# Third and fourth stage sequence by sequence

### What does this kernel compute?

```python
x = x + _layernorm(_L0_attn_ref(_layernorm(x, axis=-1), ...), axis=-1)
x = x + _layernorm(_L0_ffn_ref(_layernorm(x, axis=-1), ...), axis=-1)
x = x + _layernorm(_L1_attn_ref(_layernorm(x, axis=-1), L1_attn_w_q, L1_attn_w_k, L1_attn_w_v), axis=-1)
x = x + _layernorm(_L1_ffn_ref(_layernorm(x, axis=-1), L1_ffn_gate, L1_ffn_W1, L1_ffn_b1, L1_ffn_W2, L1_ffn_b2), axis=-1)

def _L1_attn_ref(x, w_q, w_k, w_v):     # causal, one head of 128
    ...
    scores = jnp.where(causal[None, :, :], scores, -jnp.inf)
    a = jax.nn.softmax(scores, axis=-1)
    y = jnp.einsum('bqt,btd->bqd', a, v)

def _L1_ffn_ref(x, gate, W1, b1, W2, b2):   # 16 experts, the best 3 of each row
    raw_gate = jax.nn.softmax(jnp.einsum('btd,de->bte', x, gate), axis=-1)
    _, topk_idx = jax.lax.top_k(raw_gate, TOP_K)
    mask = jax.nn.one_hot(topk_idx, raw_gate.shape[-1], dtype=raw_gate.dtype).sum(axis=2)
    gate_topk = mask * raw_gate
    gate_topk = gate_topk / jnp.maximum(jnp.sum(jnp.abs(gate_topk), axis=-1, keepdims=True), EPS)
    hidden = jax.nn.relu(jnp.einsum('btd,edh->bteh', x, W1) + b1)
    expert_out = jnp.einsum('bteh,ehd->bted', hidden, W2) + b2
    return jnp.einsum('bte,bted->btd', gate_topk, expert_out)
```

### Which lines change?

The third stage prepares only the first sequence ahead of the attention. The other sequences' return to rows, both normalizations and turning stand in program order between the blocks of the sequence before; in the last sequence's place stand the normalizations of sequence 0 for the fourth stage. Where the return to rows copied on ScalarE and transposed, it is now a product of the second stage's result with halves of the identity. The root is a seed on ScalarE (Ln, Exp, Square) and one Newton step on VectorE; the normalized rows are written by ScalarE, the residual is added on GpSimd. Loops over sequences are unrolled. The fourth stage chooses experts sequence by sequence, with the first expert's two groups of that sequence beside it; in the last pair of experts the result is normalized, added and stored by sequence. Not shown: column T of `XA` is cleared in the first stage, semaphores and buffers are renamed, and the store is one for each sequence.

```diff
+class RowNorm:
+    def __init__(self, sb, sem, n):
+        self.st, self.mv = sb("ln_st", [P, n, 6]), sb("ln_mv", [P, n, 2])
+        self.var, self.log, self.seed, self.sq, self.xy, self.r2, self.rstd, self.nmr = (
+            sb("ln_" + k, [P, n]) for k in ("var", "log", "seed", "sq", "xy", "r2", "rstd", "nmr"))
+        self.var_ready, self.seeded, self.rooted, self.written = (
+            sem("ln_var_ready"), sem("ln_seeded"), sem("ln_rooted"), sem("ln_written"))
+    def begin(self, dve, step, src, lo, n, waits=()):
+        for q in range(lo, lo + n):
+            for at, s, c in waits:
+                if at == q - lo:
+                    dve.wait_ge(s, c)
+            ins = dve.bn_stats(self.st[:, q, :], src(q))
+        step(ins)
+        for q in range(lo, lo + n):
+            ins = dve.bn_aggr(self.mv[:, q, :], self.st[:, q, :])
+        step(ins)
+        r = slice(lo, lo + n)
+        dve.tensor_scalar(self.var[:, r], self.mv[:, r, 1], LN_EPS, None, ALU.add).then_inc(self.var_ready, 1)
+    def seeds(self, act, step, k, lo, n):
+        r = slice(lo, lo + n)
+        act.wait_ge(self.var_ready, k + 1)
+        step(act.activation(self.log[:, r], self.var[:, r], ACT.Ln))
+        step(act.activation(self.seed[:, r], self.log[:, r], ACT.Exp, scale=-0.5))
+        act.activation(self.sq[:, r], self.seed[:, r], ACT.Square).then_inc(self.seeded, 1)
+    def end(self, dve, step, k, lo, n):
+        r = slice(lo, lo + n)
+        dve.wait_ge(self.seeded, k + 1)
+        step(dve.tensor_tensor(self.xy[:, r], self.var[:, r], self.sq[:, r], ALU.mult))
+        step(dve.scalar_tensor_tensor(self.r2[:, r], self.xy[:, r], -3.0, self.seed[:, r], ALU.add, ALU.mult))
+        dve.tensor_scalar(self.rstd[:, r], self.r2[:, r], -0.5, None, ALU.mult)
+        step(dve.scalar_tensor_tensor(self.nmr[:, r], self.mv[:, r, 0], 0.5, self.r2[:, r], ALU.mult, ALU.mult))
+        dve.sem_inc(self.rooted, 1)
+    def write(self, act, k, src, dst, lo, n):
+        act.wait_ge(self.rooted, k + 1)
+        for q in range(lo, lo + n):
+            ins = act.activation(dst(q), src(q), ACT.Identity, bias=self.nmr[:, q:q + 1], scale=self.rstd[:, q:q + 1])
+        ins.then_inc(self.written, 1)
...
+            pool.wait_ge(x1_in, 16 * B)
+            for b in range(B + 1):
+                r = slice(owner(b) * NJ, (owner(b) + 1) * NJ)
+                pool.wait_ge(ln.written, 2 * b + 1)
+                pool.tensor_tensor(X2[:, r, :], X2[:, r, :], Y[:, r, :], ALU.add).then_inc(x_added, 1)
...
+            unshift(0, 0)
+            unshift(0, 1)
+            turn(0, 0)
+            turn(0, 1)
+            pe.wait_ge(w_in, 64)
+            for b in range(B):
+                pe.wait_ge(xnT_ready, 2 * b + 2)
+                if b > 0:
+                    pe.wait_ge(exped, b * NJ)
...
+                scores(b, 1)
+                if b + 1 < B:
+                    unshift(b + 1, 0)
+                    unshift(b + 1, 1)
                 for i in range(NJ):
+                    turn_p(b, i)
                     if i + 2 < NJ:
+                        scores(b, i + 2)
+                    pv(b, i)
+                    if i == NJ - 2 and b + 1 < B:
+                        turn(b + 1, 0)
+                if b + 1 < B:
+                    turn(b + 1, 1)
...
+            load_exp_ln(nc, act)
+            y_copy(0, 0)
+            y_copy(0, 1)
+            seeds(0, 0)
+            write(0, 0)
+            seeds(0, 1)
+            write(0, 1)
+            x_copy(0, 0)
+            x_copy(0, 1)
...
+                exp(b, 0)
+                if more:
+                    y_copy(b + 1, 0)
+                exp(b, 1)
+                if more:
+                    y_copy(b + 1, 1)
+                exp(b, 2)
+                seeds(b + 1, 0)
+                exp(b, 3)
+                write(b + 1, 0)
+                exp(b, 4)
+                exp(b, 5)
+                seeds(b + 1, 1)
+                exp(b, 6)
+                write(b + 1, 1)
+                exp(b, 7)
+                if more:
+                    x_copy(b + 1, 0)
+                    x_copy(b + 1, 1)
...
+            begin(0, 0)
+            end(0, 0)
+            begin(0, 1)
+            end(0, 1)
+            dve.wait_ge(w_in, 64)
...
+                    block_of(b, i)
+                    if i == 0:
+                        begin(b + 1, 0)
+                    if i == 2:
+                        end(b + 1, 0)
+                    if i == 4:
+                        begin(b + 1, 1)
+                    if i == 5:
+                        end(b + 1, 1)
...
+            for b in range(B):
+
+                if b > 0:
+                    turn_x(b)
+                    logit(b)
+                up(0, 32, 2 * b)
+                up(0, 32, 2 * b + 1)
+                down(0, 0, 2 * b)
+                down(0, 0, 2 * b + 1)
+                turn_g(b)
+                bias(b)
+            up(0, 32, NG)
+            for k in range(NG, EG):
+                if k + 1 < EG:
+                    up(0, 32, k + 1)
+                down(0, 0, k)
+
+            with pe.Fori(1, NE // 2) as i:
...
             act.wait_ge(b1_ready, 1)
+            for b in range(B):
+                if b + 1 < B:
+                    seeds(b + 1, 0)
+                gate_exp(b)
+                relu(0, 0, 0, 2 * b)
+                if b + 1 < B:
+                    write(b + 1, 0)
+                relu(0, 0, 0, 2 * b + 1)
+                g_copy(b)
+                b_copy(b)
+                if b + 1 < B:
+                    seeds(b + 1, 1)
+                    write(b + 1, 1)
+                    x_copy(b + 1)
+            for k in range(NG, EG):
+                relu(0, 0, 0, k)
+            with act.Fori(1, LASTI) as i:
                 t, t2, e0 = act.snap(i * EG), act.snap(i * (2 * EG)), act.snap(i * 2)
                 for k in range(EG):
+                    relu(t, t2, e0, k)
+
+            t, t2, e0 = LASTI * EG, LASTI * 2 * EG, LASTI * 2
+            for k in range(EG):
+                relu(t, t2, e0, k)
+                b = (k - NG) // 2 - 1
+                if k > NG + 1 and k % 2 == 0:
+                    ln.seeds(act, step, LNY(b), b * NJ, NJ)
+                if k > NG + 1 and k % 2 == 1:
+                    ln.write(act, LNY(b), accs, ys, b * NJ, NJ)
+            b = B - 1
+            ln.seeds(act, step, LNY(b), b * NJ, NJ)
+            ln.write(act, LNY(b), accs, ys, b * NJ, NJ)
...
+            begin(1, 0)
+            for b in range(B):
+                gate_max(b)
+                if b + 1 < B:
+                    end(b + 1, 0)
+                gates(b)
+                if b + 1 < B:
+                    begin(b + 1, 1)
+                    end(b + 1, 1)
+                accumulate(0, 0, 2 * b, True)
+                accumulate(0, 0, 2 * b + 1, True)
+                if b + 2 < B:
+                    begin(b + 2, 0)
+            for k in range(NG, EG):
+                accumulate(0, 0, k)
+            with dve.Fori(1, LASTI) as i:
                 t, e0 = dve.snap(i * EG), dve.snap(i * (2 * NBLK))
                 for k in range(EG):
+                    accumulate(t, e0, k)
+
+            def begin_y(b):
+                ln.begin(dve, step, accs, b * NJ, NJ, ((0, added, NG + LASTI * EG + NG + 2 * b + 2),))
+
+            t, e0 = LASTI * EG, LASTI * 2 * NBLK
+            for k in range(EG):
+                accumulate(t, e0, k)
+                b = (k - NG) // 2
+                if k > NG and k % 2 == 1:
+                    begin_y(b)
+                elif k > NG:
+                    ln.end(dve, step, LNY(b - 1), (b - 1) * NJ, NJ)
+            b = B - 1
+            ln.end(dve, step, LNY(b), b * NJ, NJ)
+            dve.wait_ge(ln.written, LNY(b) + 1)
+            r = slice(b * NJ, (b + 1) * NJ)
+            dve.tensor_tensor(X3[:, r, :], X3[:, r, :], Y[:, r, :], ALU.add).then_inc(y_dve, 1)
```

More of the change, by code:

```diff
@@ L1622, in _, with unshift @@
[L1622 to L1631, removed]
+            def unshift(b, g):
+                if b > 0 and g == 0:
+                    pe.wait_ge(copied, 6 * b)
+                elif b > 0:
+                    pe.wait_ge(y_copied, 2 * b + 1)
+                for u in range(4):
+                    for h in range(2):
+                        t0, c = g * FG + u * P + h, HALF * h
+                        ins = pe.matmul(front(b, g)[:, u * P + c:u * P + c + HALF], XA[:, b, t0:t0 + P], identf[:, c:c + HALF],
+                                        start=True, stop=True)
+                ins.then_inc(unshifted, 1)
@@ L1632, in scores, with turn @@
+            def turn(b, g):
+                pe.wait_ge(ln.written, 2 * b + 2)
+                if b > 0 and g == 1:
+                    pe.wait_ge(xnT_ready, 2 * b + 1)
+                for u in range(4):
+                    ins = pe.transpose(front(b, g)[:, u * P:(u + 1) * P], Y[:, b * NJ + 4 * g + u, :], identf[:, :])
+                ins.then_inc(turned, 1)
+            def scores(b, i):
                 if i < 2:
```

(245 more changed lines are left out.)

253 lines of the change are left out of this document (75 added, 178 removed).

### What did one profiled run look like?

One profiled execution on the slowest core, in us unless ns is written; L12 is line 12 of the kernel. 1 busy time (PEld: TensorE's weight loads), 2 busy tenths in 40 slices (PEclk: granted clock), 3 DMA queues, 4 the chain that ended last, 5 costly groups with the idle time before them and its releaser, 6 DMA issues. The chain is left out here.

```text
span 4487.1 us, 106381 instructions
## 1 busy us (share of the span) xinstructions
PE 3768.0 (84%) x39477; PEld 2648.4 (59%) x39477; DVE 3703.2 (83%) x8145; ACT 2680.5 (60%) x5311; POOL 2870.7 (64%) x2901
## 2 busy tenths in 40 slices
PE   1002399999999999999999999999999995669996
PEld 1001177774777657775677747776577753447775
DVE  8987599988999889998999989998899986743334
ACT  1000288875888668885788848886588853223332
POOL 4946299974999579993899839996599930000000
PEclk7555699999999999999999999999999997879998
DMA  0010111120111111111111201111111100000000
GB/s 21 0 19 10 63 35 40 41 63 23 41 40 40 49 34 40 39 40 40 44 39 40 64 20 40 40 42 57 29 40 40 40 15 22 0 8 10 9 9 21
DMA packets 74632, 146.24 MB, mean 33 GB/s; under 512 B 24058, under 2 KB 45748, under 8 KB 72244
## 3 DMA queue, kind: packets, MB, share of 16 engines
q1 hardware_dynamic: 74164, 139.97, 10.7%
HBM read 33.44 MB, written 5.77 MB: 9 GB/s over the span
## 5 line engine op out<-in xcount | busy, mean ns | idle before, releaser
L693 POOL TENSOR_TENSOR b_qk<-b_qk,b_m 128x512 f32<-128x512 f32 x768 | 974.1, 1280 | 305.7 <-DVE b_m L1286 287.5
L700 POOL TENSOR_TENSOR b_qk<-b_qk,b_rn 128x512 f32<-128x512 f32 x768 | 776.8, 1043 | 116.2 <-DVE b_rn L1308 113.9
L776 PE MATMUL b_PQ<-b_wqkv,b_xst 128*128 128x512 f32 x1536 | 791.7, 598 | 44.7 <-POOL b_xst L688 23.7
L1283 DVE TENSOR_TENSOR b_qk<-b_PQ,b_tab 128x512 f32<-128x512 f32 x768 | 529.2, 689 | 95.9 <-ACT b_sq L1062 71.2
L1098 ACT COPY b_PTz<-b_PT 64x512 f32<-64x512 f32 x768 | 444.1, 578 | 236.0 <-PE b_PT L818 231.3
L1062 ACT ACTIVATE b_sq<-b_PQ 128x512 f32<-128x512 f32 x768 | 460.5, 600 | 162.4 <-DVE b_ss L1291 109.4
L794 PEld LDWEIGHTS b_PT<-identf,b_qk 128*128 128x128 f32 x3072 | 368.9, 141 | 310.7 <-issue 291.6
L1286 DVE TENSOR_TENSOR b_m<-b_PQ,b_tab 128x512 f32<-128x512 f32 x768 | 522.9, 681 | 0.8 <-POOL b_qk L693 0.8
L1291 DVE TENSOR_REDUCE b_ss<-b_sq 128x8 f32<-128x512 f32 x768 | 503.5, 676 | 0.2
L794 PE MATMUL b_PT<-identf,b_qk 128*128 128x128 f32 x3072 | 469.9, 276 | 0.0
L1070 ACT COPY b_qTz<-b_PT 64x512 f32<-64x512 f32 x768 | 441.2, 575 | 5.3 <-PE b_PT L794 0.6
(11 more groups left out here) (261 smaller groups left out, 7128.2 us busy)
## 6 DMA issues: line engine op xcount, KB each, us to landing
b_VS<-b_V SPq DMA_DIRECT2D x192, 384.0 KB, 3.5
b_VS<-b_V SPq DMA_DIRECT2D x192, 128.0 KB, 3.4
b_wqkv<-in_L_ffn_Wqkv_dram SPq DMA_DIRECT2D x6, 1536.0 KB, 8.2
b_tab<-in_rot_dram SPq DMA_DIRECT2D x6, 1024.0 KB, 8.6
d_w<-in_L_ffn_W_dram SPq DMA_DIRECT2D x32, 128.0 KB, 2.1
b_wo<-in_L_ffn_Wo_dram SPq DMA_DIRECT2D x6, 512.0 KB, 4.0
a_X<-in_L_attn_x_dram SPq DMA_DIRECT2D x1, 2048.0 KB, 7.5
x<-a_X SPq DMA_DIRECT2D x1, 2048.0 KB, 6.7
```

The source lines that it names most:

```text
L693: pool.tensor_tensor(x, x, m2[:, c % 2, :], ALU.add).then_inc(summed, 1)
L700: pool.tensor_tensor(x, x, rn[:, j % 2, 8 * c:8 * c + 8].unsqueeze(2).broadcast_to([P, 8, DH]), ALU.mult)\
L776: pe.matmul(PQ[c % 2][:, :], xst[:, j % 2, :], wqkv[:, c * 512:(c + 1) * 512], start=True, stop=True)\
L1283: dve.tensor_tensor(qk[:, j % 2, c * 512:(c + 1) * 512].rearrange("p (h d) -> p h d", d=DH), src, ctab, ALU.mult)
```

### What were the times without the change?

| what | us |
|---|---|
| time, median of 3 runs (4490.75 to 4495.41) | 4492.45 |
| profiled execution's own time | 4488.9 |
| its span in the trace | 4487.1 |
| third stage up to the first projection, 3715.5 to 3779.5 | 64.0 |
| attention of four sequences, 3779.5 to 3899.6 | 120.1 |
| from there to the first expert product, 3899.6 to 4002.2 | 102.6 |
| experts, 4002.2 to 4453.7 | 451.5 |
| the rest, 4453.7 to 4487.1 | 33.4 |

### What was expected?

It took the attention as a chain through TensorE, VectorE and ScalarE and the expert loop as TensorE-bound; minus 39, plus 32, minus 28 and minus 14 summed to minus 49, giving 4443 us, range 4420 to 4466.

### What happened to the run time?

About level: a run takes 0.32% less time than it did.

The changed kernel takes 4479.1 us (median of 8 runs, 4472.35 to 4480.94) against 4492.35 us (8 runs, 4490.75 to 4495.41): a ratio of 0.9968, 95% interval 0.9957 to 0.9978. It is faster by 13 us, where 49 were forecast.

A forecast was written before the change was run, and what follows sets the result against it.

The forecast's parts named there:

- The direction: Whole kernel: faster, with chance 0.94; the same 0.02, slower 0.04.
- the attention's term: Third stage's attention: added VectorE work, ScalarE writes and a turn lengthen the chain 8 us a sequence, plus 32.
- The writes: Attention: each sequence gains 16 ScalarE writes of a block, placed ahead of an exponential in order; no separate size.
- VectorE had no room in the first blocks: Attention: VectorE has little room in the first six blocks, so most of about 6.6 us a sequence lengthens the chain.
- The forecast's own way to slower: Nothing overlaps: normalization adds 80 us for 32 in the attention, fourth-stage rounds take 31 for 25; about 4515 us; slower 0.04.
- The other terms: Outside the attention: front of the third stage minus 39 us, front of the fourth minus 28, end minus 14.
- The front of the third stage: Before the attention: only sequence 0 goes ahead, 25 us for 64, minus 39.
- The front of the fourth: Expert choice in four rounds: about 102 us with entry, but eight first-expert groups are done inside, minus 28.
- a round: Fourth stage's front, one sequence's expert choice: about 10 us, plus some 15 us in series behind it; 25 us.
- The end: After the expert loop: one sequence's normalization and store, 14 us for 33, less 5 us of delay, minus 14.
- held-up groups: End of the expert loop: seeds and writes on ScalarE hold up the last groups, 5 us.

### Why was the prediction wrong?

The direction was right and the size was not. The step that failed is the attention's term: it was forecast to grow by 8 us a sequence, 32 in all, and grew by 66.8. That the third stage's attention lengthened by 56%, from 120.1 to 186.9 us, is the main cause that the kernel gained 13 us and not 49. Three omissions make up the gap.

- The return to rows was not priced there at all. It is 32 products a sequence and a copy between them, in order ahead of the first block's turn; the time from the first block's reciprocal to the second's went from 2.2 to 10.0 us. With the return put ahead of the attention it was 4.5 us and the attention 12 us shorter, though the front was 19 us longer. With TensorE at full clock in both kernels, the return is 3.4 us of this time, in three of the four sequences.
- The writes were named as standing ahead of an exponential, but the sum gave them and the turn together 1.4 us a sequence (the 8 us less 6.6 of VectorE's work). Eight of them take 3.2 us, twice a sequence, and hold back the exponentials of the blocks of 640 and 1024. With one write of eight left, the attention was 20.8 us shorter; at full clock in both kernels, the writes are 3.3 us a sequence, and the rest of the 20.8 us is mainly the clock. The Trainium skill, ScalarE: Activation LUTs, section Rules for kernel authors, gives about 0.3 us for each activation and 0.83 ns an element, by which eight writes of 128 elements come to an estimated 3.25 us; the trace agrees with 3.19 us.
- TensorE's granted clock was not in the sum. It was 1.00 through the attention of the kernel before, and between 0.89 and 0.93 in the four sequences of the changed one. An interval of the same work took 7.94 us at 1.00 and 10.00 us at 0.66, another 6.57 us at 1.00 and 8.23 us at 0.79; all such differences within the changed kernel add up to 13 of the 66.8 us. With the return ahead of the attention and seven of eight writes and statistics left out, the clock was 1.00 in three sequences and 0.96 in the first, so its fall follows from the added work. What makes it fall stays open: in the third sequence it fell within half a microsecond after waits of 0.68 and 1.89 us, but a wait of 1.80 us there, and waits of 3.0 us with one write of eight left, were passed at 1.00. The Trainium skill, TensorE: Matmul & The Clock Gate, section HAM oscillation, tells of a kernel whose TensorE waits between bursts of products and starts each burst at the slow level again; the trace agrees in part: the products after the waits of 0.68 and 1.89 us turned slow, those after 1.80 and 3.0 us did not.

What held in that term: VectorE had no room in the first blocks. With seven of eight statistics left out, a sequence was 3.9 us shorter on average; at full clock on both sides, the time from the first to the second reciprocal was 6.12 us for 7.94, so 1.8 of the 2.0 us left out there came off. And with the return ahead and seven of eight writes and statistics left out, the attention was 137.2 us, 50.4 of the 67 us shorter. Of the 4.0 us that its third sequence still has over the kernel before, the turn ahead of the next projections makes 1.9, the intervals with the roots 1.0 and those with what is left of the statistics 1.4, less 0.3 in the others.

The forecast's own way to slower, in which nothing overlaps, put the attention at 80 us more; 66.8 came nearer to it than to 32. The kernel was still faster, by what the other terms gave.

The other terms held. The front of the third stage was forecast 39 us shorter and was 38.2. The front of the fourth was forecast 28 us shorter, and was 24.4: a round took 27.2 to 29.6 us rather than 25, and in each of the first three an operation of VectorE was held up by GpSimd's addition for 1.75 to 2 us. The end was forecast 14 us shorter and was 16.5, with 4.3 us lost to held-up groups for a forecast of 5.

4 us of the trace's difference lie ahead of the change, in stages that it leaves as they were but for one cleared column. In all five traces with the change the third stage begins 3 to 6.5 us later than in the one trace of the kernel before; what makes this stays open, and the eight runs of the changed kernel alone lie up to 8.6 us apart.

### What carries over to other kernels?

In this kernel, work moved beside a chain of small steps on several in-order queues was free only where its own engine waited longer than the work at that very place of the queue; busy shares of 62% or 37% over the stage did not tell this. Price each moved piece on every engine that it touches, with the trip it waits for, and ask what stands behind it in the queue: here a copy, eight writes and two groups of products each delayed the one step that the chain needed next. And when work is put into a stretch in which TensorE ran at its full clock, price its products at the lower level too: here this made 13 of 67 us.

### What did the runs show of the hardware?

An addition on GpSimd can hold an operation of VectorE up until it ends. In the choice of experts VectorE's timeline has the same operation (L2202) at 0.29 us and, beside an addition, at 2.04 us:

```profile
3946.58 0.29 DVE L2202 TENSOR_TENSOR d_hot<-d_hot,d_best 128x128 f32<-128x128 f32 x1
...
3948.41 0.29 DVE L2201 TENSOR_REDUCE d_best<-d_hot 128x8 f32<-128x128 f32 x1
3948.73 2.04 DVE L2202 TENSOR_TENSOR d_hot<-d_hot,d_best 128x128 f32<-128x128 f32 x1
3950.81 0.29 DVE L2206 TENSOR_TENSOR d_chosen<-d_chosen,d_hot 128x128 f32<-128x128 f32 x1
```

GpSimd's timeline shows its addition from 3948.27 to 3950.62:

```profile
3948.27 2.35 POOL L1978 TENSOR_TENSOR X<-X,Y 128x1024 f32<-128x1024 f32 x1 [34.39 <-ACT Y L1597]
```

The reduction, with one operand, runs beside it at its usual 0.29 us; the operation with two operands in SBUF ends 0.15 us after the addition. The Trainium skill, SBUF — State Buffer, section Who interferes with whom, states that a VectorE instruction with two SBUF inputs and a GpSimd one that reads SBUF do not run together and that the second to start waits for the first; the trace agrees. In the attention, where VectorE's operations beside the additions read PSUM or one operand, none is stretched: the reciprocal at 3867.95 takes 0.16 us and the copy at 3869.12 takes 0.89 us for two, beside an addition from 3867.22 to 3869.57.

Two operands in SBUF are not the only case. At the kernel's end a TENSOR_SCALAR with one tensor operand, which takes 0.17 us in the attention (3858.86), takes 0.68 us and ends 0.04 us after an addition, in the timeline of all engines:

```profile
4466.97 2.34 POOL L1982 TENSOR_TENSOR X<-X,Y 128x1024 f32<-128x1024 f32 x1 [6.03 <-ACT Y L1597]
...
4468.67 0.68 DVE L1572 TENSOR_SCALAR d_ln_var<-d_ln_mv 128x8 f32<-128x8 f32 x1
```
